# The head of a two-layer image kernel: order of first loads, place of the mean-path products, erf and variance steps, number of unread matmuls

**Profile.** How to read it: one execution, slowest core, us unless ns; L and a number is a source line. 1 busy time by engine, 2 the same in 40 slices (tenths; PEclk the granted TensorE clock), 3 DMA queues, 4 the chain that set the end, 5 groups by cost and what they waited for, 6 DMA issues and landing times.

```text
span 318.9 us, 3947 instructions; the slowest of 8 cores (314.7 to 318.9 us)
## 1 busy us (share of the span) xinstructions
PE 265.8 (83%) x1260; PEld 139.8 (44%) x1260; DVE 243.4 (76%) x493; ACT 168.0 (53%) x250; POOL 78.1 (24%) x133
## 2 busy tenths in 40 slices
PE   0087879999999979967799999999997773999990
PEld 0065555545555546523354545555453331453440
DVE  1756468589898557755859999989898799999523
ACT  3432443452353146455336657575755967899550
POOL 4933700033300360300321310131013212222310
PEclk9997697999999999999899999999999979699997
DMA  7999620557994352750035646635750461378884
GB/s 181 298 318 273 136 78 4 175 131 247 231 230 163 97 195 75 259 184 20 25 113 133 182 94 186 128 73 103 232 98 18 76 119 31 52 118 146 127 136 137
DMA packets 25138, 44.82 MB, mean 141 GB/s; under 512 B 5850, under 2 KB 19640, under 8 KB 25117
## 3 DMA queue, kind: packets, MB, share of 16 engines
q1 hardware_dynamic: 20109, 33.49, 35.0%
q0 software_dynamic: 5008, 11.07, 21.0%
HBM read 13.43 MB, written 19.45 MB: 103 GB/s over the span
## 4 chain that ended last, share of the span: by engine, by line
PE 26%; DVE 18%; ACT 4%; issue 3%; SPq 1%; DMA 1%; DVEq 0%; ACTq 0%
PE ps_md L1387 13%; PE ps_nums L1279 6%; DVE sums L1200 5%; PE ps_md L1279 4%; DVE hl L1200 2%; DVE sums L1177 2%; DVE xin L1237 2%; PE ps_md L1285 1%; PE ps_nums L1285 1%; ACT xq L871 1%; DVE sh L1221 1%; DVE hl L1177 1%; DMA edge<-sums 1%; SPq L627 1%; DVE w L1228 1%
## 5 line engine op out<-in xcount | busy, mean ns | idle before, releaser
L1387 PE MATMUL ps_md<-hl,w 128*128 128x448 f16 (+1 forms) x378 | 79.8, 356 | 2.7 <-DVE w L1125 2.7
L577 POOL DMA_DIRECT2D sh<-hl x84 | 40.4, 489 | 112.2 <-PE ps_md L1387 96.4
L1387 PE MATMUL ps_md<-sh,w 128*128 128x448 f16 (+3 forms) x294 | 63.6, 356 | 5.1 <-ACT x L861 5.1
L861 ACT ACTIVATE x<-ps_md,yb 128x448 f32<-128x448 f32 x42 | 26.5, 635 | 58.0 <-PE ps_md L1387 41.9
L1387 PEld LDWEIGHTS ps_md<-hl,w 128*128 128x128 f16 x378 | 36.9, 99 | 39.4 <-DVE w L1125 4.3
L1387 PEld LDWEIGHTS ps_md<-sh,w 128*128 128x128 f16 (+1 forms) x294 | 28.3, 98 | 33.5 <-ACT x L861 6.4
L1139 DVE BATCH_NORM_STATS2 st<-x 128x6 f32<-128x464 f32 x42 | 26.3, 635 | 18.7 <-ACT x L861 18.7
L1279 PE MATMUL ps_md<-sums,cst 128*128 128x448 f32 x60 | 26.6, 541 | 0.9 <-DVE edge L1221 0.9
L1279 PE MATMUL ps_nums<-sums,cst 128*128 128x448 f32 x60 | 26.6, 539 | 0.7 <-DVE w L1237 0.7
L1200 DVE TENSOR_TENSOR_SCAN sums<-xq 128x464 f32<-128x464 f32 x24 | 25.2, 1106 | 0.0
L871 ACT ACTIVATE xq<-x,nb,rs 128x448 f32<-128x448 f32 x30 | 20.5, 748 | 3.0 <-DVE sums L1200 1.8
(11 more groups left out here) (188 smaller groups left out, 406.0 us busy)
## 6 DMA issues: line engine op xcount, KB each, us to landing
out_xP<-x SPq DMA_DIRECT2D x13, 703.5 KB, 5.2
xin<-in_xP SPq DMA_DIRECT2D x9, 672.0 KB, 6.1
sh<-hl SPq DMA_DIRECT2D x84, 56.0 KB, 2.6
out_xP<-w POOLq DMA_DIRECT2D x5, 703.5 KB, 7.0
out_xP<-xin POOLq DMA_DIRECT2D x4, 703.5 KB, 6.9
out_xP<-stg POOLq DMA_DIRECT2D x4, 703.5 KB, 6.7
sums<-in_xP SPq DMA_DIRECT2D x4, 672.0 KB, 12.7
hl<-stg SPq DMA_DIRECT2D x3, 672.0 KB, 6.6
```

The source lines that it names most:

```text
L577: eng.dma_start(sh[row:row + EACH, SLOT[c], parts, 2:2 + CPX], hl[place:P:SHIFT_PERIOD, tiles, src_parts, a:a + CPX]).then_inc(ready[SLOT[ ...
L861: nc.scalar.activation(x1_rows(n, c), pixels(ps_m[m % 2][:, a:a + CPX]), ACT.Identity, bias=yb[:, n:n + 1], scale=1.0 / WS).then_inc(s_me, 1)
L1387: last = nc.tensor.matmul(ps_m[m % 2][:, 0:CPX + e], w16[0:k_rows, i, f, wpart, n * P:(n + 1) * P], rhs, start=(t == 0), stop=(t == len(te ...
```

**Starting point.**

- time, median of 3 runs: 323.85 us (321.41 to 324.37)
- profiled execution, its time: 320.69 us
- its span, slowest core (5): 318.9 us
- spans of the 8 cores: 314.7 to 318.9 us
- PE busy in the span: 265.8 us (83%)
- DVE busy: 243.4 us (76%)
- ACT busy: 168.0 us (53%)
- POOL busy: 78.1 us (24%)
- mean granted TensorE clock, core 5: 0.950

**Task.**

```python
def layer0(x, w_h, b_h, w_c, b_c, w_r1, b_r1, w_r2, b_r2, w_p, b_p):      # x: 16 x 56 x 56 x 384
    xs = cycle_shift_vertical(x, 2)               # channel c moved by (-2,-1,0,1,2,1,0,-1)[c % 8] rows
    x_h = xs @ w_h + b_h
    x_w = x_h
    x_c = x @ w_c + b_c
    a = jnp.mean(x_h + x_w + x_c, axis=(1, 2))
    a = jax.nn.gelu(a @ w_r1 + b_r1, approximate=False) @ w_r2 + b_r2
    a = softmax(a.reshape(B, C, 3).transpose(2, 0, 1), axis=0)
    out = x_h * a[0] + x_w * a[1] + x_c * a[2]
    return out @ w_p + b_p

def layer1(x):
    s = box_sum(x, 2, 5)                          # along the width
    num = box_sum(s * s, 3, 20)                   # along the channels
    denum = box_sum(box_sum(x * x, 2, 5), 3, 20) * norm
    return jnp.nan_to_num(num / denum, nan=1.0)

x = x + layer0(gn(x), ...)
x = x + layer1(gn(x))
```

**Change tried.**

`XH`, the number of counted steps of the gelu chain, goes from 12 to 17. The rest, one by one:

- The queue loads all of x and the group matrices before w_h and w_r1, which came after the fourth chunk of x. w_c, w_r2, w_p and the rest keep their places.
- On TensorE `branch(0)` and the bias product move from the start to behind the group moments of image 0. The 14 and 10 unread matmuls there become 12, which wait for the fifth chunk of x written in float16. Those in "hidden" go from 12 to 9, those in "gate" from 10 to 8.
- ScalarE writes r_h in "norm0", together with r_c and ahead of the pads; r_c came behind the pads.
- `joined` forms the variance from the unscaled sums, in one dependent step less.
- The two erf polynomials, six dependent steps by Horner's rule, are summed by pairs: the blob holds their coefficients in another order, with a zero ahead.

```diff
-    put("erf", np.repeat(np.stack([ERF_TOP, ERF_LOW], 1).reshape(1, -1), P, 0))
+    erf = np.stack([(0.0,) + ERF_TOP, (0.0,) + ERF_LOW], 1).reshape(4, 2, 2)[[0, 2, 1, 3]]
+    put("erf", np.repeat(erf.transpose(1, 0, 2).reshape(1, -1), P, 0))
...
             for c in range(4):
                 load_x(c)
-            load_w(wh_in, whT, s_w)
-            load_w(wr1, w_r1, s_w)
-            load_x(4)
             small = at["small"][1]
             sp.dma_start(cst[:, 0:small], blob[:, 0:small]).then_inc(s_const, 16)
             sp.dma_start(vec[:, :], vecs).then_inc(s_vec, 16)
-            for c in range(5, CHUNKS):
+            for c in range(4, CHUNKS):
                 load_x(c)
             load_ones("group00", LAST_SLAB, s_one)
+            load_w(wh_in, whT, s_w)
+            load_w(wr1, w_r1, s_w)
             load_w(wc[:, :, :], wcT, s_wc)
...
                     rstd_start(act, s_v0, s_l0, s_r0, var0, lnv0, rs0, img)
+                    if img == 0:
+                        branch(0, r_h, 2.0)
+                        branch(1, r_c, 1.0)
+
                     act.wait_ge(s_padv, img + 1)
...
                     ins.then_inc(s_pad, 1)
                     if img == 0:
-                        branch(1, r_c, 1.0)
                         act.wait_ge(s_wp, 16)
...
-                    if i < 0 and c == CHUNKS - 1:
-                        branch(0, r_h, 2.0)
...
-            def joined(step, gs, ps, share):
+            def joined(step, gs, ps, share, var):
 
                 step.then(nc.vector.tensor_reduce(gs[:, :, :], ps.rearrange("p m (k s) -> p m s k", s=2), AX.X,
                                                   ALU.add))
-                step.then(nc.vector.tensor_scalar(gs[:, :, :], gs[:, :, :], share, None, ALU.mult))
+                step.then(nc.vector.scalar_tensor_tensor(var[:, :], gs[:, :, 0], share * share, gs[:, :, 0], ALU.mult,
+                                                         ALU.mult))
+                step(nc.vector.scalar_tensor_tensor(var[:, :], gs[:, :, 1], share, var[:, :], ALU.mult, ALU.subtract))
+                step.then(nc.vector.tensor_scalar(gs[:, :, 0], gs[:, :, 0], share, None, ALU.mult))
...
-                    joined(step, gs0, stat_ps, GROUPS / C)
-                    step.then(nc.vector.tensor_tensor(var0[:, :], gs0[:, :, 0], gs0[:, :, 0], ALU.mult))
-                    step.then(nc.vector.tensor_tensor(var0[:, :], gs0[:, :, 1], var0[:, :], ALU.subtract))
+                    joined(step, gs0, stat_ps, GROUPS / C, var0)
...
-                    coef = k("erf", CQ).rearrange("p (k s) -> p k s", s=2)
-                    src = coef[:, 0, :]
-                    for t in range(1, len(ERF_TOP)):
-                        nc.vector.scalar_tensor_tensor(ef[:, :], src, hp[:, 2:3], coef[:, t, :],
-                                                       ALU.mult, ALU.add).then_inc(s_erf, 1)
-                        dve.wait_ge(s_erf, (len(ERF_TOP) - 1) * (i + 1) + t)
-                        src = ef[:, :]
+                    coef = k("erf", CQ)
+                    step(nc.vector.scalar_tensor_tensor(ef[:, 6:14], coef[:, 0:8], hp[:, 2:3], coef[:, 8:16],
+                                                        ALU.mult, ALU.add))
+                    step.then(nc.vector.tensor_tensor(hp[:, 5:6], hp[:, 2:3], hp[:, 2:3], ALU.mult))
+                    step(nc.vector.scalar_tensor_tensor(ef[:, 2:6], ef[:, 6:10], hp[:, 5:6], ef[:, 10:14],
+                                                        ALU.mult, ALU.add))
+                    step.then(nc.vector.tensor_tensor(hp[:, 6:7], hp[:, 5:6], hp[:, 5:6], ALU.mult))
+                    step.then(nc.vector.scalar_tensor_tensor(ef[:, 0:2], ef[:, 2:4], hp[:, 6:7], ef[:, 4:6],
+                                                             ALU.mult, ALU.add))
...
-            pe.wait_ge(s_w, 16 * 2)
-            branch(0, wh_in)
-            keep_busy(14, high(x1_flat[:, 0:P + CPX]))
-
-            pe.wait_ge(s_sRc, 2)
-            for t in range(KT):
-                last = nc.tensor.matmul(hc_ps, wr1[:, t, :], bias2[:, t:t + 1], start=(t == 0), stop=(t == KT - 1))
-            last.then_inc(s_sR, 1)
-            pe.wait_ge(s_one, 16)
-            keep_busy(10, one16)
+            pe.wait_ge(s_hi, CHUNKS - 2)
+            keep_busy(12, hl[:, 0, 0, HALO:HALO + P + CPX])
...
                 if what == "norm0":
+                    pe.wait_ge(s_one, 16)
                     pe.wait_ge(s_m0, i + 2)
                     group_moments(stat_ps, mp0, ("group", "slab")).then_inc(s_g0, 1)
                     if i < 0:
+                        pe.wait_ge(s_w, 16 * 2)
+                        branch(0, wh_in)
+
+                        pe.wait_ge(s_sRc, 2)
+                        for t in range(KT):
+                            last = nc.tensor.matmul(hc_ps, wr1[:, t, :], bias2[:, t:t + 1], start=(t == 0),
+                                                    stop=(t == KT - 1))
+                        last.then_inc(s_sR, 1)
                         pe.wait_ge(s_wc, 16)
                         branch(1, wc)
...
                     last.then_inc(s_h, 1)
                     if i < 0:
-                        keep_busy(12, one16)
+                        keep_busy(9, one16)
...
                     last.then_inc(s_a, 1)
                     if i < 0:
-                        keep_busy(10, one16)
+                        keep_busy(8, one16)
```

More of the change, by code:

```diff
@@ L178, in build @@
     STILL_AT, STILL_STEP = STILL[0], STILL[1] - STILL[0]
-    XG0, XG1, XH, XA = 14, 15, 12, 10
+    XG0, XG1, XH, XA = 14, 15, 17, 10
     READS = ((0, 1, 2, 3, 4, 5, 6), (6, 5, 4, 0, 1, 2, 3))
@@ L283, in build @@
         hp = sb("hp", [CQ, 8])
-        ef = sb("ef", [CQ, 2])
+        ef = sb("ef", [CQ, 14])
         gel = sb("gel", [CQ, 1])
@@ L451, in build @@
         s_ca = sem("softmax_steps")
-        s_erf = sem("erf_steps")
         s_bs = sem("bias_steps")
@@ L1150, in do @@
                     dve.wait_ge(s_g1, j + 1)
-                    joined(step, gs1, stat1_ps, GROUPS / C * (SLAB / CPX))
-                    step.then(nc.vector.tensor_tensor(var1[:, :], gs1[:, :, 0], gs1[:, :, 0], ALU.mult))
-                    step.then(nc.vector.tensor_tensor(var1[:, :], gs1[:, :, 1], var1[:, :], ALU.subtract))
+                    joined(step, gs1, stat1_ps, GROUPS / C * (SLAB / CPX), var1)
                     nc.vector.tensor_scalar(var1[:, :], var1[:, :], 0.0, EPS, ALU.max, ALU.add).then_inc(s_v1, 1)
```

**Outcome.** New time over old: 1.0073, so slower.

| | before | after |
|---|---|---|
| time, median of 20 runs | 322.57 us | 325.12 us |
| ratio of the times | | 1.0073 (95%: 1.0044 to 1.0102) |
| profiled execution, its time | 320.69 us | 326.31 us |
| its span, slowest core | 318.9 us (core 5) | 324.4 us (core 3) |
| spans of the 8 cores | 314.7 to 318.9 us | 318.6 to 324.4 us |

The account below looks back on a forecast made before the run. The head, a chain of small dependent steps fed by loads that keep the DMA engines full, was taken to set the end; 0.3 + 1.0 + 0.2 = 1.5 us off a 323.85 us median gave 322.2 us, range 319.0 to 325.0.

Parts of the forecast that it names:

- What the hidden product waits for: Mean path in the head: the hidden product waited for r_c, written at 34.02 us, not for the statistics.
- When the weights land: Loads in the head: w_r1 should land about where the group matrices landed before, 26.7 us.
- the price of the products after that: Mean path after 26.7 us: first product 4.16 us or quick, second 2.59, bias and copy 0.7 and 0.4; r_c 33.1 to 34.6.
- a small gain of 0.3 us: r_c against 34.02 us: a gain of 0.9 or a loss of 0.6, likeliest 0.3 gained.
- The 1.0 us from fewer unread matmuls and a shorter erf: Ahead of the gate products: nine unread matmuls for 12 take 1.1 us less, erf saves 0.6 so gelu stays about ahead.
- the 0.6 us that the prediction had estimated for erf: Gelu ahead of the gate products: erf polynomial in three dependent rounds instead of six saves an estimated 0.6 us.
- The pads: Padded x in the head: written about 2 us later, but their shifted copies are not needed before 57 us.
- The way to a slower kernel: Fold products at the slow clock: first 27 take 8.9 instead of 6.23 us, time about 327; slower by over 1% 0.08.
- From the head to the end: Whole kernel: TensorE works almost without a gap from the first projection, so the head's gain or loss should reach the end.

**Why the prediction was wrong.**

Two products form the weights of the mean path, w_h times w_r1 and then w_c times w_r1. The group moments sum the statistics by group, and the unread matmuls are those of `keep_busy`, whose result nobody reads.

**The forecast** was a gain of 1.5 us, to 322.2 us (323.85 less 1.5 is 322.35) in a range of 319.0 to 325.0, with 0.08 on slower by over 1%. It started from a median of 323.85 us over three runs; over 20 runs the kernel before had 322.57, so that the distance of the new median from the range looks smaller than the miss in the change itself: about 2.4 us lost where 1.5 were to be gained. The kernel became 0.7% slower (ratio 1.0073, interval 1.0044 to 1.0102), with a median of 325.12 us, just outside the range. The main cause is the clock of TensorE: the change lets TensorE stand idle ahead of the mean-path products, they and what follows run at the lower of its two clocks, and r_c (w_c multiplied by w_r1), for which the hidden product, the first of the gate network, waits, is written at 35.4 us instead of 32.2 us (mean of the cores). With 17 more unread matmuls that kept TensorE busy, and nothing else changed, r_c came at 31.1 us and the ratio went from 1.0073 to 0.9944 (0.9900 to 0.9989). And in the kernel before, with nothing but its 24 unread matmuls ahead of the group moments taken out, the second product took 4.06 to 4.16 us on all eight cores instead of 2.23 to 2.59.

**What the hidden product waits for.** The prediction said that it waits for r_c and not for the statistics, so that earlier statistics bring nothing by themselves. That held in every kernel: the group moments came 2.9 us sooner after the change and the hidden product 3.2 us later.

**When the weights land.** It said that w_r1 lands where the group matrices had landed, at about 26.7 us. Before the change these landed at 24.1 to 26.8 us on the eight cores, 25.5 on the mean; after it w_r1 landed at 24.9 to 27.3, 26.0 on the mean, and the first mean-path product started at 26.1. It held within half a microsecond.

**The step that failed: the price of the products after that.** It took 2.59 us for the second product and 0.7 for the bias product whatever happened, and left only the first one open (2.6 or 4.2 us); so it had 6.4 to 7.9 us from the landing to r_c (its own terms add up to 6.3 for the lower end), with the likeliest at a small gain of 0.3 us. Measured were 9.3 us: 3.7 to 4.2 for the first product, 1.0 for the bias product, 4.05 to 4.13 for the second, on every core. The durations had been measured in the kernel before behind 14 and 10 unread matmuls. The change kept 12 of those 24, and they ended at 22.67 us on the slowest core; TensorE stood for 2.3 us up to the group moments and for 1.8 more up to the weights. In 28 to 36 us its granted clock was 0.50, where the kernel before had 1.00 up to 32. The Trainium skill puts it so, in "TensorE: Matmul & The Clock Gate", Part 1: "the default state is throttled, and activity releases the throttle". The traces agree on the first use: the same product took 4.16 us as TensorE's first work in the kernel before and 2.14 us behind 29 unread matmuls. They agree less on the release: in 28 to 36 us of the slowest core after the change TensorE was counted busy without a break, and the clock stayed at 0.50. A duration read from a trace holds for the clock that its surroundings gave it, and the change took the surroundings away.

**The core that the numbers came from.** They were read from the slowest core of before, where r_c was written at 34.02 us. The mean of its eight cores was 32.17. The group matrices landed late on that core too, at 26.7 us against 25.5 on the mean. The same sum, set on the means, gives r_c at 31.9 to 33.4 us: 0.3 gained to 1.2 lost, where the core alone gave 0.9 gained to 0.6 lost. So even with its own prices the prediction had little reason for a gain of 0.3 us there.

**The 1.0 us from fewer unread matmuls and a shorter erf.** It was said that the gate products, the second of the gate network, wait for the unread matmuls behind the hidden product and not for gelu, and that 9 for 12 bring them forward by about the difference. From the start of the hidden product to that of the gate products the kernel before took 5.2 us, the changed one 5.0, and the changed one with TensorE kept busy 4.1. So the 1.0 us were real, but only at the upper clock. There the shorter erf is what sets the limit: on 7 of the 8 cores of that last kernel the gate products waited for gelu and began 4.1 us after the hidden product began; the 2 cores of the kernel before that waited for gelu had 4.7, and the difference is the 0.6 us that the prediction had estimated for erf. With the change alone this did not come through: at the lower clock the hidden product itself gave 0.9 us back (2.05 for 1.15). The gate products behind were slow, about 3.84 us, on 4 of 8 cores after the change and on none before. The kernel before with the same trimming and the new erf and variance had them slow on 3 of 8, and no change of its time could be made out (1.0011, 0.9971 to 1.0052).

**The pads.** That the padded copies of x are written later and do no harm held: from the first fold product to the first projection it took 10.1 us before and 10.3 after.

**The way to a slower kernel.** The prediction named the clock, but in the fold products and at 327 us. These did not change their pace: the first 27 took 6.14 us on the slowest core, where the prediction had 6.23 from before. The clock fell earlier, ahead of the mean-path products (on two cores, where the first of them took 3.73 and 3.79 us, early in it), where the prediction did not look for it.

**From the head to the end.** The first projection was 3.9 us late on the mean; the ratio amounts to 2.4 us, with 1.4 to 3.3 in its interval. In other runs the two were nearer: without the new erf, variance and counts of unread matmuls the change was 2.7 us late at the first projection and 3.5 us in time (1.0110), with 12 and 10 unread matmuls behind the hidden and gate products 2.4 and 2.3 us (1.0072), and with TensorE kept busy ahead of the mean-path products 1.6 us early and 1.8 us faster (0.9944). One traced execution each, whose cores differ by several microseconds, can't tell whether later slack took up a part of the change's 3.9 us; that stays open.

**What to carry to other kernels.**

Work that is moved out from behind unread matmuls is to be priced at the lower clock, all of it up to where a trace shows the upper clock again, and not only its first instruction. An engine made free early by a better order of loads is no gain while TensorE idles for the next weights: fill that gap; here 17 more unread matmuls turned a loss of 0.7% into a gain of 0.6%. Take the durations and waits of several cores before a sum of tenths of a microsecond is built on them.

**What the runs showed of the hardware.**

On most cores TensorE's clock did not come back through the mean-path products. On the slowest core after the change it was counted busy for all of 28 to 36 us, with matmuls of 96 columns and their weight loads, and its granted clock stayed at 0.50. Core 4 of the same execution had the upper clock again at the end of the second product (0.55 in 34 to 35 us, 1.00 in 35 to 36), and its hidden product took 1.15 us; on one core of another run, the change with 12 and 10 unread matmuls behind the hidden and gate products, the upper clock was back before 29 us in the same work. With TensorE kept busy ahead of them, the same products ran at 1.00 for all of 24 to 32 us of core 3.

The clock can also fall some time after a gap. With the order of loads and products alone changed, TensorE of core 3 had stood for 2.4 us up to 25.2 us and then worked without a break; its granted clock read 1.00 in 25 to 26 us, 0.97 in 26 to 27 and 0.50 in 27 to 28, and the first product took 2.88 us.

The granted clock of a row reads 1.00 in 16 to 24 us of core 3 after the change, where 12 matmuls of 448 columns took 4.66 us, 0.39 each, the pace at which they run at 0.50 elsewhere (9 in 3.52 us from 38.78 on). On core 0 of the same execution the column reads 1.00 for all of 24 to 36 us, and the two mean-path products there took 4.15 and 4.13 us, as on the other cores. Early in a trace the durations tell the clock better than the granted-clock column does.
